# Centring the values inside their own product in a fused attention and mixture-of-experts block

## The chip, the cores and the metric

The kernel runs on one core of a Trainium2 chip. A time is the device time of one execution in microseconds (us), lower is better. The engines are TensorE (PE in the profile, with PEld for its weight loads), VectorE (DVE), ScalarE (ACT), GpSimd (POOL) and SyncE (SP), which here issues transfers. Each engine works through its own list of instructions in the written order and waits at semaphores.

## The reference

Input are 8 sequences of 256 tokens with 128 features. Three steps follow each other: half a mixture-of-experts layer (8 experts, the best one for each token), linear attention with a short convolution, and the same mixture-of-experts layer again. Each step works on the layer-normalised tokens and adds its result to them. The part that matters here, cut to its lines:

```python
q = q * cos + rotate_half(q) * sin
k = k * cos + rotate_half(k) * sin
kv = jnp.einsum('bshd,bshe->bhde', k, v)
ksum = k.sum(axis=1)
vsum = v.sum(axis=1)
num = jnp.einsum('bshd,bhde->bshe', q, kv) * scale + vsum[:, None, :, :]
den = jnp.einsum('bshd,bhd->bsh', q, ksum) * scale + seq_len
return num / den[..., None]
```

With m = vsum / seq_len, the quotient is m + q.(kv - ksum m) * scale / den. So a kernel may use the key-value sums of the centred values, v - m, and add m at the end. Both kernels do this; they differ in where the centring is done.

## The kernel before, in words

The program is written by hand for each engine; nothing plans it. It has three stages: the first experts (23 tiles of 128 sorted tokens), the attention, and the second experts. The attention works on four blocks, a = 0 to 3, each of 512 tokens, which are two sequences. The order of each engine's work in it is a list of calls at the end of the engine's part, and the lists of different blocks are interleaved: while block a is being finished, block a + 1 is projected.

Products that must be accurate are made as three float16 products that accumulate into one bank of PSUM: high times high, high times low, low times high (rows_of, lines L1275 to L1277, for results with tokens in the rows; columns_of, lines L1283 to L1285, for results with features in the rows). Others are made as float32 products, of which each is two records of MATMUL in the trace.

For block a the steps that the change touches are these:

- PE, means(a), lines L1326 and L1328: the sums of the block's tokens (xsum, written by ScalarE beside the float16 copy of the tokens) are multiplied with the value weights. Two float32 products of 128 columns spread the sum of the values over all partitions, one for each sequence, and a third of 2 columns gives it as a column.
- ACT, means(a), lines L568 and L570: vneg, the negative mean of the values on all partitions (128x256), and vbias, the mean with the convolution's bias, which is added when the block is gated.
- PE, values_by_rows(a): the values into bank 3, four groups of three float16 products. ACT, values(a), line L547, copies them to vrow.
- PE, keys_values(a), line L1345: keys times values, and times a column of ones, into bank 6.
- DVE, mask_kv(a), lines L999 to L1003: kvc = sums of products - ksum times mean (two operations, one for each sequence), then kvm = kvc times a mask of the heads, then ksm from ksum.
- PE, denominators(a), line L1354, then DVE invert(a), ACT spread(a) (line L553), PE turn_reciprocals(a) (L1361), DVE scale_q(a) (L1016), PE numerators(a) (L1368), DVE gate_mix(a) (L1024), PE output(a) (L1377), DVE add_attention(a) (L1031).

PE's norm_attention(a) (L1243) turns the block's tokens. In the last blocks the router of the second experts is woven in: raw_turn (L1146), logits (L1151), and ranks (L1160, L1161), for whose result DVE's in_order waits (L740). keep_busy (L1141) are products on a zero tile. In the experts' stages a tile is 12 float16 products (L1200 to L1202), one for the bias (L1211), four float32 products (L1213) and a turn (L1188).

Of the kernel before, what the change touches and what calls it, by code (L numbers as in the profile page):

```python
# [7 lines left out]
P = 128  # L8
D = 128
TOKENS, SEQ = 2048, 256  # L10
# [90 lines left out]
def program(nc, x_in, w1_in, bias_in, w2_in, wattn_in, lepe_in, taps_in, cf_in, ch_in, sel_in, out):  # L101
    with ExitStack() as ctx:
        def sb(name, shape, dt=F32):
            return ctx.enter_context(nc.sbuf_tensor(name, shape, dt))
# [87 lines left out]
        cwh, cwl = sb("cwh", [P, TAPS, P], F16), sb("cwl", [P, TAPS, P], F16)  # L192
        lepe64 = sb("lepe64", [P, 1])
        xsum = [sb(f"xsum{a}", [P, 2]) for a in range(4)]
        vneg, vbias = sb("vneg", [P, 2, 2, P]), sb("vbias", [P, 2, 2])
        gate = sb("gate", [P, 2, STEP])
        vrow = sb("vrow", [P, 4, P + 1])
        kvc, kvm, ksm = sb("kvc", [P, 2, P]), sb("kvm", [P, 2, P]), sb("ksm", [P, 2, HEADS])
        den, rden = sb("den", [P, 4, HEADS]), sb("rden", [P, 4, HEADS])
        rspread = sb("rspread", [P, 4 * HEADS, DK])  # L200
        qn, att = sb("qn", [P, STEP]), sb("att", [P, 2, SEQ])
# [236 lines left out]
        def _(sc):  # L438
# [95 lines left out]
            def attention_weights():  # L534

                sc.wait_ge(attn_loaded, 64)
                nc.scalar.activation(wah[:], wattn[:, 0:5, :], ACT.Copy, scale=WSCALE).then_inc(wah_ready, 1)
                sc.wait_ge(convw_ready, 1)
                nc.scalar.activation(lepe64[:], lepe_b[:], ACT.Copy, scale=WSCALE)
                nc.scalar.activation(cwh[:], convw[:], ACT.Copy, scale=WSCALE).then_inc(wah_ready, 1)  # L540

            def values(a):
# [20 lines left out]
            def means(a):  # L563

                sc.wait_ge(means_ready, a + 1)
                if a > 1:
                    sc.wait_ge(gated_ready, a - 1)
                nc.scalar.activation(vneg[:, a % 2, :, :], bank[0][:, 0:2 * P].rearrange("p (b d) -> p b d", b=2), ACT.Copy,  # L568
                                     scale=-1.0 / SEQ)
                nc.scalar.activation(vbias[:, a % 2, :], bank[0][:, 2 * P:2 * P + 2], ACT.Identity, scale=WSCALE / SEQ,  # L570
                                     bias=lepe64[:]).then_inc(means_copied, 1)

            def payload(g, t0, t1):
# [95 lines left out]
        def _(v):  # L669
            steps = [0]  # L670

            def link(ins):

                steps[0] += 1
                ins.then_inc(dve_step, 1)
                v.wait_ge(dve_step, steps[0])
# [316 lines left out]
            def mask_kv(a):  # L993

                v.wait_ge(kv_ready, a + 1)
                v.wait_ge(means_copied, a + 1)
                kv = bank[6][:, 0:2 * (P + 1)].rearrange("p (b c) -> p b c", b=2)
                for b in range(2):
                    last = nc.vector.scalar_tensor_tensor(out=kvc[:, b, :], in0=vneg[:, a % 2, b, :], scalar=kv[:, b, P:P + 1],  # L999
                                                          in1=kv[:, b, 0:P], op0=ALU.mult, op1=ALU.add)  # L1000
                link(last)
                nc.vector.tensor_tensor(kvm[:], kvc[:], mask[:, None, :].to_broadcast([P, 2, P]), ALU.mult)
                nc.vector.tensor_tensor(ksm[:], mask[:, None, 0:P:DK].to_broadcast([P, 2, HEADS]),  # L1003
                                        kv[:, :, P:P + 1].to_broadcast([P, 2, HEADS]), ALU.mult).then_inc(kvm_ready, 1)

# [131 lines left out]
        def _(pe):  # L1137
# [128 lines left out]
            def block_of(half, a, t):  # L1266

                at = TAPS // 2 + (t % 2) * P
                return half[a][:, t // 2, at:at + P]

            def rows_of(b, w, a):

                for t in range(4):
                    o = bank[b][:, t * P:(t + 1) * P]
                    nc.tensor.matmul(o, block_of(xah, a, t), wah[:, w, :], start=True, stop=False)  # L1275
                    nc.tensor.matmul(o, block_of(xah, a, t), wal[:, w, :], start=False, stop=False)
                    last = nc.tensor.matmul(o, block_of(xal, a, t), wah[:, w, :], start=False, stop=True)  # L1277
                return last

            def columns_of(b, high, low, a, shift=0, start=True, stop=True):  # L1280
# [23 lines left out]
            def values_by_rows(a):  # L1304
                if a:
                    pe.wait_ge(vrow_copied, a)
                if a > 1:
                    pe.wait_ge(x_updated, a - 1)
                rows_of(3, 2, a).then_inc(vrow_ready, 1)

            def gates(a):
                pe.wait_ge(q_used, a + 1)
# [2 lines left out]
            def means(a):  # L1315

                if a:
                    pe.wait_ge(q_used, a)
                else:
                    pe.wait_ge(wal_ready, 2)  # L1320
                    pe.wait_ge(gelu_ready, NT)
                    pe.wait_ge(y_copied, NT)
                    pe.wait_ge(xl_ready, NT)
                pe.wait_ge(xah_ready, a + 1)
                for b in range(2):
                    nc.tensor.matmul(bank[0][:, b * P:(b + 1) * P], xsum[a][:, b:b + 1].to_broadcast([P, P]), wattn[:, 2, :],  # L1326
                                     start=True, stop=True)
                nc.tensor.matmul(bank[0][:, 2 * P:2 * P + 2], wattn[:, 2, :], xsum[a][:], start=True, stop=True  # L1328
                                 ).then_inc(means_ready, 1)

            def conv(a, *taps_now):
# [198 lines left out]
```

## Time and profile before

| | |
|---|---|
| median of 3 runs | 204.81 us (203.21 to 205.72) |
| the profiled execution | 204.85 us, of which the span of its instructions is 203.0 us |
| busy: PE, DVE, ACT, POOL | 179.4, 128.9, 107.2, 89.9 us |
| chain that ended last | PE 61%, DVE 17%, DMA 7%, issue 5%, POOL 3%, ACT 2% |
| first experts end, attention begins | PE turns the first block at 75.49 us |
| second experts begin | first turn of a tile at 146.90 us |

The profile's times are counted from the span's start. Its slices are a fortieth of the span, 5.1 us each. A busy share says how long an engine worked, and not whether anybody waited for it; the chain that ended last says that, followed back from the last instruction. Records of back-to-back products overlap, so the distance from one start to the next is the price of a product, not its record's length.

### The profile page before, as it was taken

What the parts mean: (1) busy time and instruction counts of PE and PEld (TensorE: products, weight loads), DVE (VectorE), ACT (ScalarE), POOL (GpSimd) and SP (SyncE); (2) the same over time, 40 slices, a digit from 0 to 9 for tenths busy, and PEclk for the clock granted to TensorE, in tenths of its full rate; (3) what the DMA queues carried; (4) which work ended last, traced back from release to release, by engine and by line L of the source; (5) the groups of instructions that cost most, each with busy time, mean ns of one, the idle gap of its engine ahead of it and who ended that gap; (6) DMA issues with size and microseconds to landing.
All of it is one profiled execution on the core that took longest, in us unless ns stands there. A gap on an engine that the chain in (4) does not pass through costs nothing.

```text
span 203.0 us, 4859 instructions
## 1 busy us (share of the span) xinstructions
PE 179.4 (88%) x1594; PEld 142.5 (70%) x1594; DVE 128.9 (64%) x481; ACT 107.2 (53%) x261; POOL 89.9 (44%) x129
## 2 busy tenths in 40 slices
PE   6999988999999979998999998779776999999900
PEld 2864436999999955665758784645255999999900
DVE  0979954534263477987999979848667877333300
ACT  3667654655656754223532792834634676666600
POOL 6084067777730764720000005772250676555650
PEclk9999999999999999999999999855599999999975
DMA  6999935576784531239999600110361332310000
GB/s 157 350 401 371 357 106 184 179 269 202 203 251 169 169 96 52 56 106 382 381 375 380 239 0 27 54 59 27 130 197 28 97 92 72 92 30 16 19 20 0
DMA packets 22284, 32.46 MB, mean 160 GB/s; under 512 B 2650, under 2 KB 13022, under 8 KB 22260
## 3 DMA queue, kind: packets, MB, share of 16 engines
q1 hardware_dynamic: 16080, 25.25, 35.4%
q0 software_dynamic: 2496, 4.70, 9.0%
q10 hardware_dynamic: 3684, 2.21, 4.0%
q8 instruction: 13, 0.21, 0.4%
q14 instruction: 11, 0.09, 0.1%
HBM read 11.38 MB, written 14.41 MB: 127 GB/s over the span
## 4 chain that ended last, share of the span: by engine, by line
PE 61%; DVE 17%; DMA 7%; issue 5%; POOL 3%; ACT 2%; POOLq 1%; ACTq 0%
PE bank L1213 18%; PE bank L1200 5%; PE bank L1201 4%; PE bank L1202 4%; PE bank L1141 4%; PE bank L1151 3%; PE bank L1188 2%; PE bank L1368 2%; PE bank L1283 2%; PE bank L1285 2%; PE bank L1284 2%; DMA x<-x_in 2%; DMA sorted_y<-ybuf 2%; PE bank L1377 2%; DMA ringX<-rows,idx 2%
## 5 line engine op out<-in xcount | busy, mean ns | idle before, releaser
L1213 PE MATMUL bank<-ring,act 128*128 128x128 f32 x304 | 42.1, 282 | 0.0
L1213 PEld LDWEIGHTS bank<-ring,act 128*128 128x128 f32 x304 | 36.9, 192 | 0.0
L427 POOL DMA_INDIRECT rows<-pay,pos x16 | 15.7, 979 | 47.2 <-DVE pos L794 43.2
L433 POOL DMA_INDIRECT out<-ybuf,ringX x23 | 24.4, 1062 | 21.2 <-DVE ybuf L893 15.0
L478 ACT ACTIVATE act<-bank 128x512 f32<-128x512 f32 x46 | 27.5, 598 | 11.4 <-PE bank L1202 9.7
L1200 PE MATMUL bank<-xh,ring 128*128 128x128 f16 x152 | 27.4, 219 | 3.3 <-issue 3.0
L400 POOL DMA_INDIRECT ringX<-rows,idx x23 | 23.3, 1015 | 15.4 <-DVE idx L778 8.7
L877 DVE TENSOR_TENSOR xl<-bank,xh 128x128 f16<-128x128 f32 x46 | 13.3, 288 | 25.5 <-ACT xh L472 24.1
L1202 PE MATMUL bank<-xh,ring 128*128 128x128 f16 x152 | 27.4, 219 | 0.0
L1201 PE MATMUL bank<-xl,ring 128*128 128x128 f16 x152 | 27.4, 219 | 0.0
L472 ACT CAST xh<-bank 128x128 f16<-128x128 f32 x46 | 12.2, 266 | 24.2 <-PE bank L1188 24.2
L1141 PE MATMUL bank<-warm 128*128 128x512 f16 x68 | 22.0, 459 | 1.3 <-POOL eps L369 1.3
L407 POOL DMA_INDIRECT w1f<-sorted_y,pos x16 | 15.2, 951 | 15.0 <-DMA sorted_y<-ybuf 10.7
L886 DVE COPY ring<-table 128x1024 f16 x25 | 12.0, 482 | 15.1 <-issue 13.9
L1200 PEld LDWEIGHTS bank<-xh,ring 128*128 128x128 f16 x152 | 14.8, 98 | 5.3 <-issue 4.6
L1201 PEld LDWEIGHTS bank<-xl,ring 128*128 128x128 f16 x152 | 14.8, 98 | 0.3
L1202 PEld LDWEIGHTS bank<-xh,ring 128*128 128x128 f16 x152 | 14.9, 98 | 0.0
L1188 PE MATMUL bank<-cf,ringX 128*128 128x128 f32 x46 | 12.7, 280 | 1.3 <-DMA ringX<-rows,idx 1.3
L684 DVE BATCH_NORM_STATS2 bn<-x 128x6 f32<-128x128 f32 x48 | 10.3, 278 | 5.3 <-DMA x<-x_in 5.0
L1141 PEld LDWEIGHTS bank<-warm 128*128 128x128 f16 x68 | 7.7, 118 | 8.2 <-issue 3.8
L500 ACT ACTIVATE ybuf<-bank,ringX 128x128 f32<-128x128 f32 x23 | 10.7, 464 | 1.9 <-PE bank L1213 1.9
L893 DVE SCALAR_TENSOR_TENSOR ybuf<-ringX,ybuf 128x128 f32<-128x128 f32 x23 | 8.1, 351 | 4.9 <-ACT ybuf L500 3.8
(233 smaller groups left out, 415.8 us busy)
## 6 DMA issues: line engine op xcount, KB each, us to landing
rows<-padrow SPq DMA_DIRECT2D x4, 2128.0 KB, 16.1
ring<-table SPq DMA_DIRECT2D x13, 512.0 KB, 4.1
w1f<-w_in SPq DMA_DIRECT2D x4, 512.0 KB, 8.1
table<-w_in SPq DMA_DIRECT2D x4, 512.0 KB, 11.4
ringX<-rows SPq DMA_DIRECT2D x23, 66.5 KB, 1.9
sorted_y<-ybuf ACTq DMA_DIRECT2D x7, 192.0 KB, 3.4
x<-x_in SPq DMA_DIRECT2D x4, 256.0 KB, 5.0
rows<-xn SPq DMA_DIRECT2D x4, 256.0 KB, 5.4
```

The costliest lines, as they stand in the source:

```text
L400: nc.gpsimd.indirect_dma_start(out=ringX[:, n % RX, 1:D + 1], out_offset=None, in_=rows0, in_offset=bass.IndirectOffsetOnAxis(ap=idx[:, n: ...
L407: nc.gpsimd.indirect_dma_start(out=yback[:, t, :], out_offset=None, in_=sorted_y[0:tiles * P, :], in_offset=bass.IndirectOffsetOnAxis(ap=p ...
L427: nc.gpsimd.indirect_dma_start(out=rows1, out_offset=bass.IndirectOffsetOnAxis(ap=pos1[:, t:t + 1], axis=0), in_=pay[:, t, :], in_offset=N ...
L433: nc.gpsimd.indirect_dma_start(out=out, out_offset=bass.IndirectOffsetOnAxis(ap=ringX[:, n % RX, IDX:IDX + 1].bitcast(U32), axis=0), in_=y ...
L478: nc.scalar.activation(act[:, n % RING, :], bank[n % RING][:], ACT.Gelu, scale=1.0 / WSCALE).then_inc(gelu_ready, 1)
L877: nc.vector.tensor_tensor(xl[:, n % RING, :], bank[6 + n % 2][:, 0:P], xh[:, n % RING, :], ALU.subtract).then_inc(xl_ready, 1)
L1141: nc.tensor.matmul(bank[b][:], warm[:, 0:P], warm[:], start=True, stop=True)
L1188: nc.tensor.transpose(bank[6 + n % 2][:, 0:P], ringX[:, n % RX, 1:D + 1], ident).then_inc(tile_turned, 1)
L1200: nc.tensor.matmul(o, hi, xh[:, r, :], start=True, stop=False)
L1201: nc.tensor.matmul(o, hi, xl[:, r, :], start=False, stop=False)
L1202: last = nc.tensor.matmul(o, lo, xh[:, r, :], start=False, stop=True)
L1213: last = nc.tensor.matmul(o, act[:, n % RING, c * P:(c + 1) * P], weights_of(n)[1][:, c * P:(c + 1) * P], start=False, stop=(c == HC - 1))
```

## The change

The values are centred while they are made. rows_of gets a fourth product for each group of 128 tokens, when it is called for the values: the block's token sums, spread over 128 columns as the stationary operand, times a new tile wvneg. That tile holds the value weights times -64/256 (64 is the scale that bank 3 carries) and is made once, by ScalarE, in attention_weights. The product is float32 and accumulates into bank 3. The two spreading products in means(a), ScalarE's vneg, VectorE's two kvc operations and its wait for the means go away. The mask is multiplied straight from PSUM.

```diff
@@ -537,6 +537,7 @@
                 sc.wait_ge(convw_ready, 1)
                 nc.scalar.activation(lepe64[:], lepe_b[:], ACT.Copy, scale=WSCALE)
+                nc.scalar.activation(wvneg[:], wattn[:, 2, :], ACT.Copy, scale=-WSCALE / SEQ)
                 nc.scalar.activation(cwh[:], convw[:], ACT.Copy, scale=WSCALE).then_inc(wah_ready, 1)
...
@@ -565,9 +566,7 @@
-                nc.scalar.activation(vneg[:, a % 2, :, :], bank[0][:, 0:2 * P].rearrange("p (b d) -> p b d", b=2), ACT.Copy,
-                                     scale=-1.0 / SEQ)
-                nc.scalar.activation(vbias[:, a % 2, :], bank[0][:, 2 * P:2 * P + 2], ACT.Identity, scale=WSCALE / SEQ,
+                nc.scalar.activation(vbias[:, a % 2, :], bank[0][:, 0:2], ACT.Identity, scale=WSCALE / SEQ,
                                      bias=lepe64[:]).then_inc(means_copied, 1)
...
@@ -993,13 +992,8 @@
                 v.wait_ge(kv_ready, a + 1)
-                v.wait_ge(means_copied, a + 1)
                 kv = bank[6][:, 0:2 * (P + 1)].rearrange("p (b c) -> p b c", b=2)
-                for b in range(2):
-                    last = nc.vector.scalar_tensor_tensor(out=kvc[:, b, :], in0=vneg[:, a % 2, b, :], scalar=kv[:, b, P:P + 1],
-                                                          in1=kv[:, b, 0:P], op0=ALU.mult, op1=ALU.add)
-                link(last)
-                nc.vector.tensor_tensor(kvm[:], kvc[:], mask[:, None, :].to_broadcast([P, 2, P]), ALU.mult)
+                nc.vector.tensor_tensor(kvm[:], kv[:, :, 0:P], mask[:, None, :].to_broadcast([P, 2, P]), ALU.mult)
...
@@ -1268,13 +1262,15 @@
-            def rows_of(b, w, a):
+            def rows_of(b, w, a, centred=False):
...
-                    last = nc.tensor.matmul(o, block_of(xal, a, t), wah[:, w, :], start=False, stop=True)
+                    last = nc.tensor.matmul(o, block_of(xal, a, t), wah[:, w, :], start=False, stop=not centred)
+                    if centred:
+                        last = nc.tensor.matmul(o, xsum[a][:, t // 2:t // 2 + 1].to_broadcast([P, P]), wvneg[:], start=False, stop=True)
...
@@ -1306,7 +1302,7 @@
-                rows_of(3, 2, a).then_inc(vrow_ready, 1)
+                rows_of(3, 2, a, centred=True).then_inc(vrow_ready, 1)
...
@@ -1322,10 +1318,7 @@
-                for b in range(2):
-                    nc.tensor.matmul(bank[0][:, b * P:(b + 1) * P], xsum[a][:, b:b + 1].to_broadcast([P, P]), wattn[:, 2, :],
-                                     start=True, stop=True)
-                nc.tensor.matmul(bank[0][:, 2 * P:2 * P + 2], wattn[:, 2, :], xsum[a][:], start=True, stop=True
+                nc.tensor.matmul(bank[0][:, 0:2], wattn[:, 2, :], xsum[a][:], start=True, stop=True
                                  ).then_inc(means_ready, 1)
```

No step is called in another place. How PE's list reads for the values of the last block, first before, here with the last of the four groups and what follows it:

```order
L1275 MATMUL bank3<-wah,xah3 128x128
L1276 MATMUL bank3<-wal,xah3 128x128
L1277 MATMUL bank3<-wah,xal3 128x128
L1368 MATMUL bank4<-qn,kvm 128x256 x2
L1283 MATMUL bank7<-xah3,cwh 128x512
```

And now, with two of the four groups (the changed file's line numbers differ by a few):

```order
L1269 MATMUL bank3<-wah,xah3 128x128
L1270 MATMUL bank3<-wal,xah3 128x128
L1271 MATMUL bank3<-wah,xal3 128x128
L1273 MATMUL bank3<-wvneg,xsum3 128x128
L1269 MATMUL bank3<-wah,xah3 128x128
L1270 MATMUL bank3<-wal,xah3 128x128
```

Each group of three float16 products is now followed by a float32 one, so PE changes from float16 to float32 and back four times in a block's values.

## Rows read from the trace of the kernel before

**Rows 1.** The page, part 2: PE's busy tenths and granted clock in 40 slices.

```profile
PE   6999988999999979998999998779776999999900
...
PEclk9999999999999999999999999855599999999975
```

**Rows 2.** PE in order of time (start us, us, what): float32 products of the experts.

```profile
64.77 1.11 PE L1213 MATMUL bank<-ring,act 128*128 128x128 f32 x8
65.72 0.27 PE L1188 MATMUL bank<-cf,ringX 128*128 128x128 f32 x1
```

**Rows 3.** PE in order of time: float32 products of the attention (block 0's output).

```profile
98.00 1.05 PE L1377 MATMUL bank<-wattn,att 128*128 128x128 f32 x8
98.89 0.96 PE L1354 MATMUL bank<-ksm,qr 128*128 128x8 f32 x8
```

**Rows 4.** Chain of waits, 71 to 100 us (start us, us, what), blocks 0 and 1.

```profile
81.24 0.14 issue
...
91.13 0.60 ACT vrow L547
...
92.29 0.66 PE bank L1361 x4
```

**Rows 5.** PE in order of time, at the numerators of blocks 0 and 1.

```profile
94.08 1.03 PE L1368 MATMUL bank<-qn,kvm 128*128 128x256 f32 x4
94.95 1.06 PE L1345 MATMUL bank<-vrow,kr 128*128 128x129 f32 x8
...
105.83 0.38 PE L1285 MATMUL bank<-xal,cwh 128*128 128x512 f16 x1
106.28 1.13 PE L1368 MATMUL bank<-qn,kvm 128*128 128x256 f32 x4
107.25 0.50 PE L1345 MATMUL bank<-vrow,kr 128*128 128x129 f32 x3
```

**Rows 6.** Chain of waits, 100 to 144 us: a turn, and where VectorE takes ranks.

```profile
114.12 0.44 PE bank L1146 x4
...
120.34 0.13 PE bank L1161
...
120.50 0.30 DVE sums L740
```

**Rows 7.** PE in order of time, at the denominators of block 3.

```profile
126.10 0.60 PE L1146 MATMUL bank<-cf,x 128*128 128x128 f32 x4
126.91 1.03 PE L1354 MATMUL bank<-ksm,qr 128*128 128x8 f32 x8 [0.21 <-DVE ksm L1003]
127.79 1.04 PE L1151 MATMUL bank<-wrc,xrT 128*128 128x8 f32 x8
```

**Rows 8.** DVE in order of time: behind the masks of blocks 0, 1 and 2.

```profile
85.44 0.61 DVE L999 SCALAR_TENSOR_TENSOR kvc<-vneg,bank 128x128 f32<-128x128 f32 x2
86.08 0.42 DVE L1002 TENSOR_TENSOR kvm<-kvc,cf 128x256 f32<-128x256 f32 x1
...
87.06 0.69 DVE L947 TENSOR_TENSOR t<-bank,cf 128x512 f32<-128x512 f32 x1 [0.46 <-PE bank L1277]
...
98.43 0.69 DVE L984 TENSOR_TENSOR xal<-bank,xah 128x512 f16<-128x512 f32 x1
...
110.97 0.69 DVE L1031 TENSOR_TENSOR x<-bank,x 128x512 f32<-128x512 f32 x1 [0.36 <-PE bank L1377]
```

**Rows 9.** ACT in order of time: before the attention, and ahead of 98.43.

```profile
73.67 0.30 ACT L441 ACTIVATE std<-mv,eps 128x4 f32<-128x4 f32 x1 [1.25 <-DVE mv L687]
...
98.19 0.20 ACT L524 ACTIVATION_READ_ACCUMULATOR xah<-bank 128x1 f32 x1
```

**Rows 10.** PE and its clock: a wait and a product in time's order; one stretch.

```profile
123.16 1.16 PE L1377 MATMUL bank<-wattn,att 128*128 128x128 f32 x8 [0.50 <-DVE att L1024]
...
131.06 2.08 PE L1368 MATMUL bank<-qn,kvm 128*128 128x256 f32 x4 [0.32 <-DVE qn L1016]
...
130.00:131.00 1.00, 0.28 (x2) 0.13 (x2) 0.97 (x4) 0.99 (x4) 0.69 (x2) 0.66 0.00 0
```

More of the change, by code:

```diff
@@ L194, in program @@
         xsum = [sb(f"xsum{a}", [P, 2]) for a in range(4)]
-        vneg, vbias = sb("vneg", [P, 2, 2, P]), sb("vbias", [P, 2, 2])
+        wvneg, vbias = sb("wvneg", [P, P]), sb("vbias", [P, 2, 2])
         gate = sb("gate", [P, 2, STEP])
         vrow = sb("vrow", [P, 4, P + 1])
-        kvc, kvm, ksm = sb("kvc", [P, 2, P]), sb("kvm", [P, 2, P]), sb("ksm", [P, 2, HEADS])
+        kvm, ksm = sb("kvm", [P, 2, P]), sb("ksm", [P, 2, HEADS])
         den, rden = sb("den", [P, 4, HEADS]), sb("rden", [P, 4, HEADS])
```

## The prediction

> **What bounds the kernel now.** I read the page's slices first: in the attention, slices 15 to 25, PE is nearly always busy, and its clock stands at 9 (2.4 GHz) until it falls to 5 (1.2 GHz) in slices 26 to 28 [rows 1]. Then I followed the chain of waits through the attention. It runs mostly on PE, leaves it for ScalarE's copy of the values in block 1 [rows 4], for VectorE when the ranks are taken [rows 6], and for VectorE from the end of block 3 on. So in blocks 0 to 2 a microsecond on PE counts nearly in full, and one saved on VectorE or ScalarE counts only where PE or the chain waits for it. The change does the opposite of what this asks for: it relieves VectorE and ScalarE and loads PE.
>
> **The price of a float32 product.** Four of 128 columns in the output of block 0 take 98.89 - 98.00 = 0.89 us from start to start [rows 3], 0.22 each. They follow a float16 product of 512 columns. In the experts' stage four of the same form take 65.72 - 64.77 = 0.95 us [rows 2]; they follow float16 products of 128 columns. The 0.06 us more is paid once, at the change from short float16 products to float32 ones; back to float16 nothing shows. The new code has exactly this pattern four times in each block: three float16 products of 128 columns, then one float32. So I take 4 x (0.22 + 0.06) = 1.13 us for a block's four new products. The low end is 0.89 (no price for the four switches). A spread operand as the stationary one, as here, is not dearer than another in this trace as far as these rows tell; a high end is four switches that cost twice as much, 1.37.
>
> The Trainium skill, "TensorE: Matmul & The Clock Gate", section "Step-by-step: what each phase is for", says that TensorE's queue pulls the load of the next weights ahead of products in flight, so that a load is hidden behind the product before it. By that rule the four products would cost 0.89 us a block and the sum below would be +0.92 us, 205.7; the difference between rows 2 and rows 3 speaks against it where the product in front is short.
>
> **The change, part by part.**
>
> Removed from PE: two float32 products a block, 2 x 0.22 = 0.45 us. Added: 1.13. Net +0.68 a block, four blocks, if all of it counted: 4.52 - 1.80 = +2.72 us.
>
> Removed from VectorE: two kvc operations and the wait between them and the mask, 86.08 - 85.44 = 0.64 us a block [rows 8]. The mask's product, 0.42 us [rows 8], now reads PSUM; the kvc operations read PSUM too, and their two records of 128 columns are 0.61 together, so I leave it at 0.42 and take 0.61 as its high end. That changes nothing as long as VectorE's saving is hidden. Removed from ScalarE: vneg, less than the 0.60 that it takes for twice the columns (the copy of the values) [rows 4]. Does it reach the end? After block 0's mask VectorE waits 0.46 us for PE's keys anyway [rows 8]. After block 1's, the next operation starts at 98.43 [rows 8], which is when ScalarE has read out its sums (98.19 + 0.20) [rows 9]; that follows PE's turn of the tokens. Behind block 2's VectorE soon waits 0.36 us for PE's output [rows 8]. Only in block 3 does PE wait for ksm [rows 7]. So I give these savings nothing in blocks 0 to 2. If this cover were gone, VectorE would be the engine on the chain there, and each 0.64 would count; that is a rival below.
>
> Added to ScalarE, once, late in the first experts: wvneg, 128x128; the copy of four times the columns takes 0.60 [rows 4], so it is between nothing and that, and I take 0.3 as an estimate. ScalarE later waits 1.25 us for VectorE before the attention starts [rows 9], so it is hidden; without that cover it would cost its 0.3. No wait is added and no transfer is moved; the wait for the means goes from VectorE's queue, where it had long been met.
>
> Now the delay, followed from block to block (how much later each point comes than in the profiled execution):
>
> 1. PE's turn of block 1. Before it lie block 0's means (-0.45) and values (+1.13). PE waited 0.14 us there [rows 4], which is now filled: +0.54.
> 2. Block 1's means -0.45, its values +1.13: +1.22 at ScalarE's copy of the values, and so at the spread of the reciprocals behind it and PE's turn at 92.29 [rows 4]. The spread stands behind the copy in ScalarE's list, so this wait grows with PE and does not absorb anything.
> 3. Block 2's means and values: +0.68, 1.90. Before, PE came to the numerators of block 1 at about 106.05 (105.83 + 0.22), waited for VectorE until 106.28, and took 107.25 - 106.28 = 0.97 for them, against 94.95 - 94.08 = 0.87 where it came without a pause [rows 5]. VectorE's own chain is only 1.22 late, so PE no longer waits: 0.23 + 0.10 = 0.33 is absorbed. +1.57.
> 4. Block 3's means and values: +2.25. The ranks of the second experts stand in PE's list behind these values, and VectorE takes them at once (120.47 to 120.50) [rows 6]. So VectorE too is 2.25 late.
> 5. The denominators of block 3. PE's turn before them takes 0.44 [rows 6], so PE was free at 126.54 (126.10 + 0.44) and started at 126.91, waiting for ksm [rows 7]. With 0.64 us less on VectorE this wait is gone: 0.37 absorbed. +1.88. If VectorE's mask took its high end, 0.45 us would still be saved, which is enough.
>
> From there the chain goes through VectorE and the half-clock products unchanged, and shifts as a whole. Sum: 4 x 1.13 - 4 x 0.45 - 0.14 - 0.33 - 0.37 = **+1.88 us**. The profiled execution took 204.85 us, of which its span is 203.0; that is 0.04 over the median of the three runs, so the forecast is 204.81 + 1.88 = **206.7 us**. With 1.37 a block it would be 207.7.
>
> **The rivals.**
>
> (A) The switches cost nothing: 4 x 0.89 - 1.80 - 0.84 = +0.92, 205.7 us. For it: PE's weight loads run in parallel. Against it: rows 2 beside rows 3.
>
> (B) Not slower: the clock does not fall before block 3's end. Before, it fell at about 130.66 (0.66 granted in that microsecond, in which PE was busy for 0.28) [rows 10]. The numerators of block 3 then took 2.08 us [rows 10] instead of some 1.08 [rows 5]; the output, a second such group (1.05 at full clock [rows 3]), doubles as well. Both are on the chain, so a clock that held would give back about 2.1, and 206.7 becomes 204.6. It decides if PE's fuller list covers its waits between 128 and 131 us. Against it: those waits are for ScalarE and VectorE, behind PE's own work, and the new products lie 10 us earlier.
>
> (C) Not slower: VectorE is what sets the pace, and its relief reaches the end in blocks 0 to 2 as well: 3 x 0.64 = 1.9 less, 204.8 us. For it: the numerators of block 1 did wait for VectorE [rows 5]. Against it: the waits behind each mask, told above, of which the one for PE grows.
>
> (D) Slower by over 2%: the clock falls one block earlier. PE already waits half a microsecond before the output of block 2 (123.16) [rows 10], and its waits of that place could grow. From there to 130.7 us PE is busy 8 to 9 tenths [rows 1], some 6.5 us; at half clock that would be up to 6.5 us more, of which VectorE's work covers a part. I put 4 us on it, an estimate: 210.7. It decides if the granted clock is below 1.0 before the denominators of block 3. Against it: the change adds work to PE and only little idle time.
>
> **How the numbers follow.** The forecast has a chance of 0.52, A 0.22, B 0.12, C 0.07, D 0.07. What this measurement can tell from no change is 2%, 4.1 us: below 200.7 or above 208.9. Forecast, A, B and C all lie inside. The runs of the kernel before are spread over 2.5 us by themselves, which I take as about one to each side of any median. The range goes from B's 204.6, a little widened, to the forecast with dear switches (207.7) and some spread: 204.2 to 208.2. It leaves out D and the ends of the spread. Faster by over 2%: 0.02 (B with the clock held through to the second experts); slower by over 2%: 0.07 (D); within: 0.91.
>
> **What would show it.** The new products as records of 128 columns, two for each, with the distance from the first of a group's float32 records to the next float16 product 0.28 us (0.22 says A). Block 1's copy of the values 1.2 us later against the start of the attention; the numerators of block 1 without a wait; VectorE waiting over a microsecond more for block 3's ranks; PE no longer waiting for ksm. Behind VectorE's masks: a longer wait, not an earlier next step. The first turn of a tile in the second experts 1.9 us later. The forecast is wrong if that turn comes at the old distance from the attention's start, or if the granted clock falls or rises in another place.

## The result, and the profile after

The changed kernel takes 207.47 us (median of 6 runs, 206.56 to 208.38), beside 205.36 us for the kernel before on the same chip (6 runs, 203.21 to 205.91). The ratio is 1.011 with a 95% interval of 1.007 to 1.015. In a second series it was 207.07 us (12 runs) against 205.82 (29 runs), ratio 1.005 (1.000 to 1.010). Medians are of all runs; a ratio leaves out the runs that lie over 1.5% above the fastest of their kernel, so it is not just the quotient of the medians. The kernel became about 1 to 2 us slower, within the 2% that were called no change. The profiled execution took 206.97 us; its span is 205.2.

First the page of the changed kernel: the span, the busy times, PE's clock in 40 slices, and the chain that ended last by engine.

```profile
span 205.2 us, 4875 instructions
...
PE 181.7 (89%) x1609; PEld 145.3 (71%) x1610; DVE 126.8 (62%) x473; ACT 106.2 (52%) x258; POOL 90.0 (44%) x129
...
PEclk9999999999999999999999999856799999999995
...
PE 66%; DVE 14%; DMA 7%; issue 4%; ACT 2%; POOL 2%; DVEq 1%; POOLq 1%; SPq 0%
```

PE works 2.3 us more than before (179.4), DVE 2.1 less (128.9) and ACT 1.0 less (107.2). The chain of waits has more of PE (61% before) and less of DVE (17%): what was taken from DVE was hardly on it. The clock is low in slice 26 again (counted from 0, as in the prediction), but slices 26 to 28 read 5 6 7 where [rows 1] has 5 5 5.

Now PE in order of time (start us, us, what) in block 0's values, two groups of 128 tokens with their new products, and the step behind them.

```profile
79.79 0.22 PE L1271 MATMUL bank<-wah,xal 128*128 128x128 f16 x1
79.84 0.44 PE L1273 MATMUL bank<-wvneg,xsum 128*128 128x128 f32 x2
80.12 0.22 PE L1269 MATMUL bank<-wah,xah 128*128 128x128 f16 x1
...
80.29 0.44 PE L1273 MATMUL bank<-wvneg,xsum 128*128 128x128 f32 x2
80.56 0.22 PE L1269 MATMUL bank<-wah,xah 128*128 128x128 f16 x1
...
82.75 0.60 PE L1237 MATMUL bank<-cf,xn 128*128 128x128 f32 x4
```

A new product takes 80.12 - 79.84 = 0.28 us from start to start. A float16 one takes 0.05 to 0.06 (79.79 to 79.84). Its record says 0.44 and would mislead: records overlap. What was taken away is as forecast too: PE's step means(1) takes 0.24 us from start to start where it took 0.69, so the two spreading products cost 0.45.

PE further on: at the turn of block 0's reciprocals, the numerators of block 1, and the turn, the denominators and the numerators of block 3.

```profile
94.29 0.66 PE L1354 MATMUL bank<-cf,rspread 128*128 128x128 f32 x4 [0.55 <-ACT rspread L554]
...
108.48 0.38 PE L1281 MATMUL bank<-xal,cwh 128*128 128x512 f16 x1
108.70 1.02 PE L1361 MATMUL bank<-qn,kvm 128*128 128x256 f32 x4
109.56 1.06 PE L1338 MATMUL bank<-vrow,kr 128*128 128x129 f32 x8
...
129.14 0.60 PE L1140 MATMUL bank<-cf,x 128*128 128x128 f32 x4
129.58 0.96 PE L1347 MATMUL bank<-ksm,qr 128*128 128x8 f32 x8
...
133.70 2.08 PE L1361 MATMUL bank<-qn,kvm 128*128 128x256 f32 x4 [0.32 <-DVE qn L1010]
```

The numerators of block 1 (108.70) start 0.22 behind the product ahead, without a wait, where [rows 5] had one, and take 109.56 - 108.70 = 0.86 instead of 0.97. The denominators of block 3 (129.58) start 0.44 behind the turn, without the wait for ksm of [rows 7]. The numerators of block 3 are still at half clock, 2.08 us as in [rows 10].

DVE in order of time, behind the masks of blocks 0, 1 and 2, and ahead of the ranks.

```profile
86.78 0.42 DVE L996 TENSOR_TENSOR kvm<-bank,cf 128x256 f32<-128x256 f32 x1
...
87.96 0.69 DVE L946 TENSOR_TENSOR t<-bank,cf 128x512 f32<-128x512 f32 x1 [0.67 <-PE bank L1271]
...
100.42 0.69 DVE L983 TENSOR_TENSOR xal<-bank,xah 128x512 f16<-128x512 f32 x1 [0.71 <-ACT xah L524]
...
111.96 0.69 DVE L983 TENSOR_TENSOR xal<-bank,xah 128x512 f16<-128x512 f32 x1 [0.55 <-ACT xah L524]
...
122.58 0.22 DVE L727 TENSOR_REDUCE exsum<-ex 128x8 f32<-128x64 f32 x1 [0.80 <-ACT ex L458]
...
123.54 0.29 DVE L739 TENSOR_TENSOR_SCAN sums<-seg,bank 128x64 f32<-128x64 f32 x1 [0.29 <-PE bank L1155]
```

The mask, which now reads PSUM, still takes 0.42 us as in [rows 8]. Behind block 0's mask DVE waits longer (0.67 for 0.46) and goes on 0.11 us sooner (11.46 for 11.57 us from the attention's start), as PE's own step there comes so much sooner. Behind the masks of blocks 1 and 2 it goes on 1.0 us later than before, behind waits for ScalarE's sums that were not there.

To see where the time went I measured each stage from the attention's start, which is PE's first turn of tokens (75.49 us before, 76.50 after). That start is earlier or later by more than the effect (74.66 to 77.15 us in the eleven profiled executions of this study). The numbers below are differences between starts of records; those of the changed kernel can be checked with the rows above, as 108.70 - 76.50 = 32.20.

| us from the attention's start | before | after | later by | forecast |
|---|---|---|---|---|
| PE's turn of block 1 | 5.89 | 6.25 | 0.36 | 0.54 |
| ScalarE's copy of block 1's values | 15.64 | 16.63 | 0.99 | 1.22 |
| numerators of block 1 | 30.79 | 32.20 | 1.41 | 1.57 |
| DVE takes the first ranks | 45.01 | 47.04 | 2.03 | 2.25 |
| DVE takes the logits behind block 3's denominators | 53.38 | 55.01 | 1.63 | 1.88 |
| numerators of block 3 | 55.57 | 57.20 | 1.63 | 1.88 |
| DVE gates block 3 | 58.10 | 59.38 | 1.28 | 1.88 |
| first turn of a tile, second experts | 71.41 | 72.67 | 1.26 | 1.88 |
| first hidden product, second experts | 72.96 | 73.95 | 1.00 | 1.88 |
| from there to the end of the span | 54.6 | 54.7 | 0.1 | 0 |

### The profile page after: what moved, and what is told of

Same layout as the page of the kernel before. It is cut to its first block, busy times and chain, and to the rows that moved or that the text cites. A ratio compares the mean times of both kernels' runs of the same rounds, so it can differ in the third digit from the quotient of the medians.

```text
span 205.2 us, 4875 instructions
## 1 busy us (share of the span) xinstructions
PE 181.7 (89%) x1609; PEld 145.3 (71%) x1610; DVE 126.8 (62%) x473; ACT 106.2 (52%) x258; POOL 90.0 (44%) x129
## 4 chain that ended last, share of the span: by engine, by line
PE 66%; DVE 14%; DMA 7%; issue 4%; ACT 2%; POOL 2%; DVEq 1%; POOLq 1%; SPq 0%
PE bank L1207 17%; PE bank L1135 6%; DMA ring<-table 5%; PE bank L1194 4%; PE bank L1196 4%; PE bank L1195 4%; PE bank L1279 3%; PE bank L1281 3%; PE bank L1280 3%; PE bank L1145 3%; PE bank L1370 2%; PE bank L1273 2%; PE bank L1361 2%; PE bank L1182 2%; PE bank L1140 2%
## 5 line engine op out<-in xcount | busy, mean ns | idle before, releaser
L427 POOL DMA_INDIRECT rows<-pay,pos x16 | 15.6, 975 | 48.4 <-DVE pos L793 44.1
```

Of the source, the lines that this page charges most:

```text
L427: nc.gpsimd.indirect_dma_start(out=rows1, out_offset=bass.IndirectOffsetOnAxis(ap=pos1[:, t:t + 1], axis=0), in_=pay[:, t, :], in_offset=N ...
```

## The experiments

All distances below are from the attention's start, in the profiled execution of each kernel. Each kernel was profiled once; where the kernel before and the changed one were profiled again, the distances up to block 3's numerators repeated within 0.02 us. The theory is that TensorE's list sets the pace up to block 3, that the new products cost 0.28 us each, 0.06 of it for the change from float16 to float32, and that VectorE's relief is hidden except at block 3's ksm. The main rival is that VectorE sets the pace.

**The changed kernel again**, unchanged.

> The changed kernel once more, for a second profile. Theory 1 (the products on TensorE make all of it): the time from the first turn of the attention (75.49 us before) to the first turn of the second experts is again about 72.7 us against 71.4 before, and the attention starts at about 75.5, since the first experts are not touched by it; ratio about 1.007 to 1.010. Theory 2 (part of the loss lies ahead of the attention, in ScalarE's extra operation wvneg, which moves the table load in front of the first deviation): the attention starts again about 1 us later, at 76.5, and VectorE again waits 0.9 us for the deviations.

207.07 us, ratio 1.005 (1.000 to 1.010). The copy of block 1's values is at 16.63, the ranks at 47.05, the logits at 55.02, as the first time. The attention starts at 77.15 us, later still, but theory 2's sign is gone: VectorE waits 0.36 us for the deviations, as in the kernel before, and not 0.90. The clock went another way. PE in order of time, at block 3's numerators, and at the first turn and the first hidden product of the second experts:

```profile
134.36 1.56 PE L1361 MATMUL bank<-qn,kvm 128*128 128x256 f32 x4 [0.32 <-DVE qn L1010]
...
149.58 0.45 PE L1182 MATMUL bank<-cf,ringX 128*128 128x128 f32 x1
...
151.13 0.28 PE L1194 MATMUL bank<-xh,ring 128*128 128x128 f16 x1
```

Half of the numerators ran at the full clock (1.56 us against 2.08), and that did give time back: the gating of block 3 comes at 59.04 against 59.38, and the first turn at 149.58 - 77.15 = 72.43 against 72.67. But from there to the first hidden product it takes 151.13 - 149.58 = 1.55 us against 1.28, at a granted clock of 0.50 against 0.91 in the microsecond of the turn. So the first hidden product comes at 73.98, against 73.95: two different sums that came out alike. Up to block 3's numerators the stage lengths repeat; which record runs at which clock does not.

**The float32 products of a block grouped behind its twelve float16 ones**, so that a block has one change from float16 to float32 in place of four.

```diff
-                    last = nc.tensor.matmul(o, block_of(xal, a, t), wah[:, w, :], start=False, stop=not centred)
-                    if centred:
-                        last = nc.tensor.matmul(o, xsum[a][:, t // 2:t // 2 + 1].to_broadcast([P, P]), wvneg[:], start=False, stop=True)
+                    last = nc.tensor.matmul(o, block_of(xal, a, t), wah[:, w, :], start=False, stop=not centred)
+                if centred:
+                    for t in range(4):
+                        o = bank[b][:, t * P:(t + 1) * P]
+                        last = nc.tensor.matmul(o, xsum[a][:, t // 2:t // 2 + 1].to_broadcast([P, P]), wvneg[:], start=False, stop=True)
```

> The four float32 products of a block's values stand together behind the twelve float16 ones, so that PE changes from short float16 products to float32 once a block and not four times. Theory 1 (a switch costs 0.06 us): 3 x 0.06 x 4 = 0.7 us less than the changed kernel on the same chip, the four products 0.95 us from start to start. Rival A (nothing is lost at a switch): the same time as the changed kernel, and the four products 0.89 us either way.

In this order the other regions of the bank are started between a region's own products and its float32 one, and the values that come out are not the kernel's; only the time is read. PE in order of time, block 1's values, last float16 product, the four grouped ones, next step:

```profile
90.31 0.22 PE L1271 MATMUL bank<-wah,xal 128*128 128x128 f16 x1
90.36 1.11 PE L1275 MATMUL bank<-wvneg,xsum 128*128 128x128 f32 x8
91.31 0.38 PE L1282 MATMUL bank<-xah,cwh 128*128 128x512 f16 x1
```

Four products take 91.31 - 90.36 = 0.95 us, as in [rows 2], instead of 4 x 0.28 = 1.12. The logits come at 54.40, 0.61 before the changed kernel's 55.01. Twelve changes fewer at 0.06 would be 0.7. So a float32 product behind a short float16 one does cost 0.06 us more, each time. It is not the change of type by itself: [rows 3] change as well, behind 512 columns, and show no such price. The time is 206.79 us, ratio 1.007 (1.003 to 1.011): the 0.6 us can't be told from the changed kernel's by timings.

**The relief without the new products.** Everything that the change removes stays removed, so the values are not centred at all.

```diff
-                rows_of(3, 2, a, centred=True).then_inc(vrow_ready, 1)
+                rows_of(3, 2, a).then_inc(vrow_ready, 1)
```

> The changed kernel without the centring product: the values are not centred at all, and the two spreading products, vneg and the two kvc operations stay away too. Theory 1 (only PE's work and block 3's ksm count): 4 x 0.45 + 0.37 = 2.2 us less than before if PE's time counts in full, 1.2 to 2.2 with the waits for VectorE and ScalarE that then appear; ratio 0.989 to 0.994. Rival C (VectorE sets the pace): 1.8 + 4 x 0.64 = 4.4 us less, ratio 0.979.

203.69 us, ratio 0.994 (0.990 to 0.998). The ranks come at 44.25 (0.76 sooner than before) and the logits at 52.21, 1.17 sooner, at the small end of what was expected; 4.4 sooner, as VectorE's pace would have it, falls. Note how little comes of 4 x 0.45 = 1.80 us taken from PE: PE then waits for the other engines. Its turn of block 1 comes at 5.89 as before, behind a wait of 0.58 us for VectorE's tokens. In this execution the clock held longer: it is granted in full until 138 us, 62 from the attention's start, where it had fallen at 55 before. PE in order of time, block 3's numerators and output:

```profile
130.25 1.13 PE L1361 MATMUL bank<-qn,kvm 128*128 128x256 f32 x4 [0.32 <-DVE qn L1010]
133.01 1.16 PE L1370 MATMUL bank<-wattn,att 128*128 128x128 f32 x8 [1.63 <-DVE att L1018]
```

Both are at the full clock, and the first hidden product comes at 70.22, 2.74 sooner than before: 1.17 by the logits, the rest behind them. That is the prediction's rival B in another kernel: where the clock held, block 3's end gave time back.

**The new products alone.** The kernel before, with wvneg and the centring products. The old centring's operations stay, and their result is not used.

```diff
-                rows_of(3, 2, a).then_inc(vrow_ready, 1)
+                rows_of(3, 2, a, centred=True).then_inc(vrow_ready, 1)
...
-                nc.vector.tensor_tensor(kvm[:], kvc[:], mask[:, None, :].to_broadcast([P, 2, P]), ALU.mult)
+                nc.vector.tensor_tensor(kvm[:], kv[:, :, 0:P], mask[:, None, :].to_broadcast([P, 2, P]), ALU.mult)
```

> The kernel before with the centring product added and nothing taken away: means, vneg, the kvc operations and the wait for the means are all still done, and the mask reads PSUM, so that the kvc result is not used. Theory 1: 4 x 1.11 - 0.30 - 0.33 = 3.8 us more than before, ratio 1.0186; against the changed kernel 1.8 us of PE and 0.4 us at block 3's ksm more. If VectorE's relief were worth more than that 0.4 (rival C), it is over 2.2 us slower than the changed kernel, up to 4.4.

209.15 us, ratio 1.021 (1.012 to 1.030). The logits come 3.69 us later than before (57.07), where 3.8 was expected, and 2.06 later than in the changed kernel, where 1.8 of PE and 0.4 at ksm were. Whether the time is over 2% longer the interval does not settle. PE in order of time, at block 3's turn and denominators:

```profile
129.86 0.60 PE L1148 MATMUL bank<-cf,x 128*128 128x128 f32 x4
130.67 1.03 PE L1358 MATMUL bank<-ksm,qr 128*128 128x8 f32 x8 [0.21 <-DVE ksm L1005]
```

From turn to denominators it is 0.81 us, as in [rows 7] and not the 0.44 of the changed kernel: with the two old operations kept, PE waits for ksm again, 0.37 us. So this wait is what VectorE's relief is worth in the chain.

**VectorE's and ScalarE's relief alone.** The kernel before without vneg and kvc, so the values are not centred; the spreading products stay.

```diff
-                nc.scalar.activation(vneg[:, a % 2, :, :], bank[0][:, 0:2 * P].rearrange("p (b d) -> p b d", b=2), ACT.Copy,
-                                     scale=-1.0 / SEQ)
...
-                v.wait_ge(means_copied, a + 1)
...
-                    last = nc.vector.scalar_tensor_tensor(out=kvc[:, b, :], in0=vneg[:, a % 2, b, :], scalar=kv[:, b, P:P + 1],
-                                                          in1=kv[:, b, 0:P], op0=ALU.mult, op1=ALU.add)
-                nc.vector.tensor_tensor(kvm[:], kvc[:], mask[:, None, :].to_broadcast([P, 2, P]), ALU.mult)
+                nc.vector.tensor_tensor(kvm[:], kv[:, :, 0:P], mask[:, None, :].to_broadcast([P, 2, P]), ALU.mult)
```

> The kernel before with the centring left out on VectorE and ScalarE alone: no vneg, no kvc operations, no wait for the means; the two spreading products stay on PE and nobody reads them; the values are not centred. Theory 1 (VectorE's relief is hidden behind PE in blocks 0 to 2): 0.4 us less than before, all of it at block 3's denominators, ratio 0.998; until the ranks of block 3 nothing moves by more than 0.1 us. Rival C (VectorE sets the pace): 4 x 0.64 = 2.6 us less, ratio 0.987.

205.05 us, ratio 1.000 (0.997 to 1.003). The ranks come at 45.02 (before 45.01): 1.9 us less work for VectorE in blocks 0 to 2 moves nothing. The logits come at 53.00, 0.38 sooner. DVE in order of time, block 0's mask and what follows:

```profile
84.63 0.42 DVE L995 TENSOR_TENSOR kvm<-bank,cf 128x256 f32<-128x256 f32 x1
84.96 0.17 DVE L996 TENSOR_TENSOR ksm<-cf,bank 128x16 f32<-128x16 f32 x1
86.24 0.69 DVE L945 TENSOR_TENSOR t<-bank,cf 128x512 f32<-128x512 f32 x1 [1.11 <-PE bank L1270]
```

The wait for PE's keys, 0.46 in [rows 8], is now 1.11: it took all of the 0.65 us saved.

**The centring products in float16.** The sums are split on VectorE into a high and a low part (mh, ml, scaled by -1/256), and three products of 256 columns for each sequence replace two float32 ones. They come ahead of the values' own.

```diff
+                for b2 in range(2):
+                    if centred:
+                        o = bank[b][:, b2 * SEQ:(b2 + 1) * SEQ].rearrange("p (t c) -> p t c", t=2)
+                        for k, (s, m) in enumerate(((mh, wah), (mh, wal), (ml, wah))):
+                            nc.tensor.matmul(o, s[:, a, b2:b2 + 1].to_broadcast([P, P]), m[:, w, None, :].to_broadcast([P, 2, P]),
+                                             start=(k == 0), stop=False)
+                    for t in (2 * b2, 2 * b2 + 1):
...
```

> The changed kernel with the centring product made as three float16 products (high times high, high times low, low times high) of 256 columns for a sequence, ahead of that sequence's values, instead of two float32 products of 128 columns; the sums are split by two operations of 2 columns on VectorE. Theory 1 (all that the change costs is PE's time for these products): 6 x 0.11 = 0.67 us a block and no switch, against 1.11, so 1.8 us less than the changed kernel, and about the time of before (ratio 0.999 to 1.002). Rival (the order or the place of the products costs, not their number of passes): the time stays near the changed kernel's, ratio over 1.005.

205.38 us, ratio 1.003 (0.999 to 1.007). PE in order of time, block 1's values, the first sequence:

```profile
90.00 0.27 PE L1277 MATMUL bank<-wah,mh 128*128 128x256 f16 x1
90.11 0.27 PE L1277 MATMUL bank<-wal,mh 128*128 128x256 f16 x1
90.21 0.27 PE L1277 MATMUL bank<-wah,ml 128*128 128x256 f16 x1
90.32 0.22 PE L1281 MATMUL bank<-wah,xah 128*128 128x128 f16 x1
```

Three products take 90.32 - 90.00 = 0.32 us, 0.64 a block in place of 1.12. By that PE has 4 x 0.48 = 1.9 us less to do than in the changed kernel, but the logits come at 53.83, only 1.18 sooner, since waits come back (the numerators of block 1 take 0.97 again). They are 0.45 later than before. So the change's idea costs nothing measurable in this form, and still gains nothing.

**The mean taken from the low half of the tokens, by GpSimd.** The mean of the tokens of a sequence is subtracted from their low float16 part (xalv), and the values' third product reads that; no centring product is left. values_by_rows(0) moves behind queries(0).

```diff
-                    last = nc.tensor.matmul(o, block_of(xal, a, t), wah[:, w, :], start=False, stop=not centred)
-                    if centred:
-                        last = nc.tensor.matmul(o, xsum[a][:, t // 2:t // 2 + 1].to_broadcast([P, P]), wvneg[:], start=False, stop=True)
+                    lows = xalv[a % 2][:, t // 2, (t % 2) * P:(t % 2 + 1) * P] if centred else block_of(xal, a, t)
+                    last = nc.tensor.matmul(o, lows, wah[:, w, :], start=False, stop=True)
...
+                for b in range(2):
+                    last = nc.gpsimd.tensor_scalar(xalv[a % 2][:, b, :], xal[a][:, b, own], mneg[:, a, b:b + 1], None, ALU.add)
```

> No centring product at all: GpSimd subtracts the mean from the low float16 part of the tokens (128x512 a block) for the values' third product, and VectorE scales the sums (2 columns) first. The values of block 0 are made behind the queries. Theory 1 (PE sets the pace until block 3): like the version without any centring, 1.0 to 1.2 us less than before up to block 3's second router logits, ratio about 0.994; GpSimd has nothing to do at these places. Rival (another engine in the chain costs a wait on PE, or GpSimd and VectorE slow each other down): PE waits for GpSimd ahead of the values, ratio 1.00 or more.

A miss: 207.65 us, ratio 1.012 (1.007 to 1.017). In order of time, first PE ahead of block 1's values, then GpSimd:

```profile
91.23 0.38 PE L1297 MATMUL bank<-xal,wah 128*128 128x512 f16 x1
93.92 0.22 PE L1286 MATMUL bank<-wah,xah 128*128 128x128 f16 x1 [2.31 <-POOL xalv L416]
```

```profile
90.81 0.95 POOL L420 DMA_INDIRECT w1f<-sorted_y,pos  x1 [0.30 <-issue]
91.80 1.97 POOL L416 TENSOR_SCALAR xalv<-xal,mneg 128x256 f16<-128x256 f16 x2
```

PE waits 2.31 us. GpSimd takes 0.98 us for each half, and in its list the gathers of the first experts' results stand ahead. I had expected GpSimd to be free at these places. The logits come at 54.99, as late as in the changed kernel.

**The kernel before again**, one execution.

> The kernel before, for a second profile of it. If the attention's start moves by itself by as much as it differed between the two first profiles (75.49 and 76.50 us), it lies somewhere from 75 to 77 here; within the attention every distance is as in the first profile to 0.05 us, until the clock falls.

205.4 us. The attention starts at 76.10, so its start does move by itself. The distances are those of the first profile within 0.03 us (vrow 15.65, ranks 45.01, logits 53.37, first hidden product 72.93). Here too the clock's pattern differs. Two stretches of one microsecond, 141 to 143 us, of this kernel (stretch; its length; busy shares of PE, PEld, DVE, ACT, POOL; PE's granted clock; DMA share, GB/s):

```profile
141.00:142.00 1.00, 1.00 (x7) 0.51 (x7) 0.90 (x7) 0.55 (x2) 0.00 (x0) 1.00 0.00 0
142.00:143.00 1.00, 0.00 (x1) 0.00 (x0) 0.86 (x7) 0.00 (x0) 0.00 (x0) 1.00 0.00 0
```

In the first profile of the same kernel the granted clock was 0.50 in both. Here it had fallen again when the second experts began (0.50 granted from 146 to 147 us), and their first turn (71.39 against 71.41) and first hidden product come at the same distances.

**The same by ScalarE**, which takes the two halves in its own list, behind the means of block 0 and behind the turn or the gates in the others.

```diff
-                    last = nc.gpsimd.tensor_scalar(xalv[a % 2][:, b, :], xal[a][:, b, own], mneg[:, a, b:b + 1], None, ALU.add)
+                    last = nc.scalar.activation(xalv[a % 2][:, b, :], xal[a][:, b, own], ACT.Identity, bias=mneg[:, a, b:b + 1])
```

> As low_centred, with no centring product, but the mean is subtracted from the low part by ScalarE (two operations of 256 columns a block, 0.6 us together by the like of its other copies), which has a gap of 0.5 to 3 us at each place, and not by GpSimd, which took 1.8 to 2.0 us for it and had eight gathers ahead of block 1's. Theory 1 (PE sets the pace until block 3, and GpSimd's list was what spoilt low_centred): no wait of PE ahead of any block's values; block 3's second router logits 1.0 to 1.2 us sooner after the attention's start than before (53.38 to 52.2 or 52.4), ratio 0.993 to 0.996, below both kernels. Rival (the chain through ScalarE, which also copies the values and spreads the reciprocals, takes the gain back): block 3's logits at 53.0 or later, ratio 0.998 or more.

203.85 us (12 runs) against 205.04 (17 runs), ratio 0.994 (0.990 to 0.998). ACT in order of time, the low half of block 0; then PE at the start of block 1's values:

```profile
78.82 0.91 ACT L538 ACTIVATE xalv<-xal,mneg 128x256 f16<-128x256 f16 x2
```

```profile
90.69 0.38 PE L1296 MATMUL bank<-xal,wah 128*128 128x512 f16 x1
90.90 0.22 PE L1285 MATMUL bank<-wah,xah 128*128 128x128 f16 x1
```

ScalarE needs 0.91 us for both, PE has no wait ahead of the values, and the logits come at 52.37, 2.64 sooner than in the changed kernel and 1.01 sooner than before. That is 0.16 behind the relief with no centring at all (52.21). This version beats both kernels, in the timings too: its interval lies below 1 and below both of the changed kernel's. (Its profiled execution, at 205.58 us, was the longest of its twelve; the distances up to the logits are read from it, not the rest.)

## Why the prediction was right, and where it was off

The forecast was 206.7 us, 1.88 over before; the profiled execution gives 206.97 and the medians 207.47 and 207.07. All are inside the range. But part of that agreement is luck: the profiled execution is 2.12 us longer, of which the stages give +1.1 (1.00 up to the second experts' first hidden product and 0.1 after) and the attention's late start 1.0, in this one execution. The steps one by one:

- **The price of a product** (0.28, 1.13 a block): measured 0.28 from start to start, four of them 4 x 0.28 = 1.12. Grouped, they fall to 0.95 and the logits come 0.61 sooner, so the 0.06 behind a short float16 product holds. Rival A, free changes, falls. By the rule of the Trainium skill ("TensorE: Matmul & The Clock Gate", "Step-by-step: what each phase is for") that the next load is pulled ahead and hidden, four products would be 0.89 us. This trace does not agree for a float32 product behind a float16 one of 128 columns: it shows 1.12. The record of a float32 load is 0.19 us long there, and the float16 product ahead gives way after 0.06. That this is why the load isn't hidden would fit, but no run separates it.
- **wvneg** (0.3 on ScalarE, hidden): its record is 0.30 us. Of the five profiled kernels that have it the attention starts at 75.19 to 77.15 us, of the six that don't at 74.66 to 76.97. Nothing shows within this scatter, and VectorE's wait for the deviations is 0.90 us in the first profile and 0.36 in the other four.
- **Steps 1 and 2**: **the term for the wait before PE's turn of block 1 was mis-sized.** I took 0.14 from the chain's "issue" piece; what counts is the distance from the start at which PE was free to the start that it made, 81.38 - 81.08 = 0.30 in the profile before (80.86 + 0.22 = 81.08, 0.22 being the price of a product of 512 columns):

```profile
80.86 0.38 PE L1285 MATMUL bank<-xal,wah 128*128 128x512 f16 x1
81.38 0.63 PE L1243 MATMUL bank<-cf,xn 128*128 128x128 f32 x4
```

  So 0.30 is absorbed and not 0.14, and with rounding the stages come +0.36 and +0.99 for +0.54 and +1.22. As forecast, the turn behind the spread of the reciprocals is as late as the copy (94.29 - 76.50 = 17.79 for 16.80). All later points inherit these 0.16 to 0.25 us.
- **Step 3** (0.33 absorbed at block 1's numerators, less 0.68 added): from +0.99 to +1.41 it is +0.42, forecast +0.35. The wait is gone and the product takes 0.86 for 0.97, as said.
- **Step 4** (+0.68): from +1.41 to +2.03 it is +0.62. One sign given for it is missing: VectorE does not wait over a microsecond more for PE's ranks. It waits 0.80 us for ScalarE's ex just before and then 0.29 for the ranks, where before it waited 0.13.
- **Step 5** (ksm, 0.37): from +2.03 to +1.63 it is 0.40. Shown twice: kept operations bring back 0.81 from turn to denominators, and the relief alone gives 0.38 at the logits and nothing before.
- **"From there it shifts as a whole": this step failed.** The first turn of the second experts is 1.26 us late and not 1.9, and the clock comes back in another place, which the prediction named as a sign of being wrong. The shift shrinks from +1.63 at block 3's numerators to +1.28 at their gating, and to +1.00 at the first hidden product. The last 0.27 goes with the clock: from the tile's first turn to the first hidden product it was 1.55 us before and 1.28 in this profile, the only one of the eleven in which practically the whole stretch ran at the full clock; the other ten have 1.52 to 1.55. DVE in order of time, at the gating of block 3, first in the kernel before, then in the changed one with the last of the ranks, shows the first part:

```profile
133.59 0.88 DVE L1024 SCALAR_TENSOR_TENSOR att<-bank,vbias,gate 128x256 f32<-128x256 f32 x2 [0.63 <-DVE run L795]
```

```profile
135.33 0.16 DVE L794 TENSOR_TENSOR run<-run,sums 128x8 f32<-128x8 f32 x1
135.88 0.88 DVE L1018 SCALAR_TENSOR_TENSOR att<-bank,vbias,gate 128x256 f32<-128x256 f32 x2 [0.39 <-DVE run L794]
```

  In the changed kernel DVE waits 0.39 us before the gating, and the gating starts 135.88 - 133.70 = 2.18 us after the numerators. Before, it was 2.53 (131.06 to 133.59) with numerators of the same 2.08 us. The kernel before (twice) and the one with the products alone have 2.53; the changed, the grouped and both kernels with the mean in the low half have 2.18. In the four profiles in which these numerators ran at the full clock at least in part, the gating comes 1.83 us behind their start. What the 0.35 us are is open: no run changes this part alone. Two things go with them. All profiles with 2.53 have the old centring, and in all of them GpSimd's issues of transfers (L427) stand elsewhere. One starts 0.95 us behind the numerators, and the next only at 2.67, after a wait:

```profile
133.73 0.97 POOL L427 DMA_INDIRECT rows<-pay,pos  x1 [0.74 <-DVE pos L794]
```

  In the profiles with 2.18 they follow each other without such a wait, 1.27 us apart. VectorE's short operations are longer in the former too (the last of the ranks 0.21 us for 0.16). Whether one causes the other isn't shown.
- **Rival B** (the clock holds through block 3): not in this execution. In the second one it held for half of the numerators, and the gating came 0.34 us sooner. With the relief without products it held through both, and block 3's end gave back 2.74 - 1.17 = 1.57 us, not the 2.1 that the rival was priced at. The numerators were overpriced in it: at the full clock the gating comes 1.83 us behind their start and not 2.18 or 2.53, because VectorE is busy with the ranks until then (in the relief alone its last operation on them ends at 132.05 and the gating starts at 132.08).
- **Rival C** (VectorE sets the pace, 1.9 less): falls, by the relief alone (ranks 45.02 against 45.01).
- **Rival D** (the clock falls a block earlier): falls. The prediction's time for the fall before, 130.66, was a misreading: a mean of 0.66 between 1.00 and 0.50 puts it a third into that microsecond, at 130.3, or 54.8 from the attention's start. Granted clock in the profile after, one-microsecond stretches (columns as above):

```profile
131.00:132.00 1.00, 0.62 (x6) 0.53 (x6) 0.82 (x6) 0.80 (x2) 0.76 (x1) 1.00 0.20 68
132.00:133.00 1.00, 0.77 (x4) 0.37 (x3) 0.86 (x6) 1.00 (x1) 0.70 (x2) 0.56 0.19 68
133.00:134.00 1.00, 0.58 (x3) 0.44 (x4) 0.93 (x5) 0.99 (x5) 0.69 (x2) 0.50 0.01 0
...
142.00:143.00 1.00, 1.00 (x9) 1.00 (x10) 0.86 (x9) 1.00 (x1) 0.00 (x0) 0.82 0.00 0
143.00:144.00 1.00, 0.55 (x3) 0.06 (x3) 0.90 (x7) 0.24 (x2) 0.00 (x0) 1.00 0.00 0
```

  By the same working it falls at about 132.1 us here, 55.6 from the attention's start, between the denominators and the numerators of block 3 as before, and is back at full by 143 us for some three microseconds.

What stays open besides the 0.35 us: the stages explain +1.1 us, while the two intervals of the timings have 1.007 to 1.010 in common, which is +1.4 to +2.0. Whether the rest is the scatter of the attention's start or a real delay in the first experts can't be told from single profiles.

## What to carry to other kernels

Work taken from an engine is worth only what somebody on the chain waits for it: here 0.65 us of VectorE a block turned into longer waits in three blocks and was worth 0.37 in the fourth. Work added to the engine that sets the pace counts nearly in full (0.28 us each), less the waits that it fills; size those waits from start to start on that engine, not from the chain's pieces. And before adding a product for a correction, look for an operand that can carry it: the mean subtracted from the low half on an engine with room, and no product at all, was the one form that centres the values and beat the kernel before.

## What the runs showed of the hardware

- A float32 product of 128 columns costs 0.28 us behind a float16 one of 128 columns and 0.22 behind a float32 one (grouped, four take 0.95). Three float16 products of 256 columns take 0.32 us together.
- The same kernel gets its full clock back in different places in different executions (granted 0.50 or 1.00 in the same stretch). In the kernel before that moved neither the first turn of the second experts (71.41 and 71.39 us from the attention's start) nor their first hidden product (72.96 and 72.93). In the changed one it moved the turn (72.67 and 72.43) and not the hidden product (73.95 and 73.98).
- GpSimd took 0.98 us for adding a column to 128x256 float16 values, ScalarE 0.91 for two of them.
